# Matmul order and the sharing of a low part in a recommendation tower

## The edit

At (0,0) the split passes of the unit before, (1,3), go ahead of the pairs and the whole part; at other units the order stays. (1,1) has 2560 split columns instead of 2304. GpSimd's part of (1,0) is 1792 columns instead of 1536, and it waits until VectorE has made the low part of the half-turn. The gathers read their indices from the full table of them, without the copy.

```diff
-SPLIT_COLS = {(0, 0): 4 * BANK, (1, 0): 5 * BANK, (1, 1): 9 * BANK // 2, (1, 2): 9 * BANK // 2, (1, 3): 5 * BANK}
+SPLIT_COLS = {(0, 0): 4 * BANK, (1, 0): 5 * BANK, (1, 1): 5 * BANK, (1, 2): 9 * BANK // 2, (1, 3): 5 * BANK}
-FAR_COLS = {(1, 0): 3 * BANK, (1, 3): 7 * BANK // 2}
+FAR_COLS = {(1, 0): 7 * BANK // 2, (1, 3): 7 * BANK // 2}
...
-            def pick(k, g):
-
-                nc.gpsimd.tensor_copy(idx_now[g][:, :], rows[:, bass.ds(k * 4, 4)]).then_inc(idx_ready, 1)
-
...
-                    pool.wait_ge(idx_ready, k + 1)
-                if last == 4 and c + 1 < NB:
-                    wait(pool, gather_done[1 - g], (nth_of(c + 1, j, 2) - 1) * 64)
-                    pick(k + 1, 1 - g)
...
-                        in_offset=bass.IndirectOffsetOnAxis(ap=idx_now[g][:, s:s + 1], axis=0),
+                        in_offset=bass.IndirectOffsetOnAxis(ap=rows[:, 4 * k + s:4 * k + s + 1], axis=0),
...
                 if is_far(c, (1, 0)):
+                    if c + 2 < NB:
+                        pool.wait_ge(turn_lo_ready, at(c + 2, j) - DIRECT + 1)
                     far_low(at(c, j), *slots(c, 1), (1, 0))
...
+                    def split_before():
+
+                        kb, far = (k - 1, is_far(c - 1, before[0])) if pos == 0 else (k, is_far(c, before[0]))
+                        split_part(before[0], index - 1, before[2], before[3], before[1],
+                                   fars(kb, before[0]) if far else None)
+
+                    if before and x[0] == 0:
+                        split_before()
                     if x[0] == 0 and c + 1 < DIRECT:
                         pairs(c + 1, acc, start=True)
                     elif x[0] == 0:
...
                     whole_part(x, index, slot, sslot, acc)
-                    if before:
-                        kb, far = (k - 1, is_far(c - 1, before[0])) if pos == 0 else (k, is_far(c, before[0]))
-                        split_part(before[0], index - 1, before[2], before[3], before[1],
-                                   fars(kb, before[0]) if far else None)
+                    if before and x[0] == 1:
+                        split_before()
                     before = x, acc, slot, sslot
```

More of the change, by code:

```diff
@@ L125, in build_tower @@
         rows = sb("rows", [P, NB * 4], i32)
-        idx_now = [sb(f"idx_now{g}", [P, 4], i32) for g in range(2)]
         gathered = [sb(f"gathered{g}", [P, 4 * D]) for g in range(2)]
@@ L194, in build_tower @@
         rows_ready = sem("rows_ready")
-        idx_ready = sem("idx_ready")
         gather_done = [sem(f"gather_done{g}") for g in range(2)]
@@ L439, in _ @@
             pool.wait_ge(rows_ready, 1)
-            pick(0, 0)
             gather(0, None)
```

## The computation

```python
e = jnp.stack([tbl_f[ids[:, f]] for f in range(32)], axis=1)   # (1024, 32, 64)
def cin(h, x0, W, b):                                          # W: (128, H * 32)
    z = jnp.einsum('bhd,bmd->bhmd', h, x0).reshape(bsz, H * M, d)
    return relu(jnp.einsum('bcd,oc->bod', z, W) + b[None, :, None])
out0 = cin(e, e, W0, b0)
out1 = cin(out0[:, :64], e, W1, b1)
z = concat([out0[:, 64:], out1], axis=1).sum(-1)
h = relu(concat([z, dense_ctx], 1) @ W_top1 + b_top1)
y = relu(h @ W_top2 + b_top2) @ W_top3
```

## Where the time went without the edit

| what | value |
|---|---|
| time, median of 3 runs | 2095.55 us (2094.05 to 2095.7) |
| profiled execution | 2095.21 us, span 2093.4 us |
| TensorE matmul busy | 2055.0 us, 98% |
| VectorE busy | 2027.9 us, 97% |
| ScalarE busy | 1590.7 us, 76% |
| GpSimd busy | 1329.1 us, 63% |
| granted TensorE clock | 0.997 |
| GpSimd's copy of indices | 64 of 1120 ns |

### Profiler output for the unedited kernel

How to read it: one execution, slowest core, us unless ns; L and a number is a source line. 1 busy time by engine, 2 the same in 40 slices (tenths; PEclk the granted TensorE clock), 3 DMA queues, 4 the chain that set the end, 5 groups by cost and what they waited for, 6 DMA issues and landing times.

```text
span 2093.4 us, 23482 instructions
## 1 busy us (share of the span) xinstructions
PE 2055.0 (98%) x7116; PEld 1311.5 (63%) x7116; DVE 2027.9 (97%) x784; ACT 1590.7 (76%) x4938; POOL 1329.1 (63%) x450
## 2 busy tenths in 40 slices
PE   3999999999999999999999999999999999999999
PEld 1666666666666666666666666666666666666664
DVE  4999999999999999999999999999999999999992
ACT  2778778778778778778778778778778778778774
POOL 4667667667667667667667667667667667666210
PEclk9999999999999999999999999999999999999999
DMA  6787677777677677677777677777776677677640
GB/s 192 181 198 163 173 188 161 173 188 161 172 190 160 172 188 161 173 189 161 173 188 160 173 189 159 174 190 156 175 190 157 174 191 156 174 191 157 165 89 1
DMA packets 163520, 351.98 MB, mean 168 GB/s; under 512 B 24609, under 2 KB 84769, under 8 KB 163266
## 3 DMA queue, kind: packets, MB, share of 16 engines
q1 hardware_dynamic: 155202, 342.09, 68.1%
q0 software_dynamic: 8192, 8.40, 1.6%
HBM read 187.34 MB, written 12.59 MB: 96 GB/s over the span
## 4 chain that ended last, share of the span: by engine, by line
PE 92%; DVE 3%; issue 2%; DMA 1%; ACT 1%; POOL 1%; SPq 0%; DVEq 0%; POOLq 0%; ACTq 0%
PE out L594 89%; DVE prods L491 2%; PE out L667 1%; DVE low L518 1%; DMA gathered<-table,idx_now 1%; PE out L714 1%; POOL gathered L427 1%; DMA hid<-act 0%; ACT out L801 0%; PE out L703 0%; PE out L717 0%; PE out L696 0%; PE spare L703 0%; PE spare L696 0%; ACT prod_hi L763 0%
## 5 line engine op out<-in xcount | busy, mean ns | idle before, releaser
L594 PE MATMUL out<-prods,w_sb 128*128 128x512 f32 (+1 forms) x2304 | 998.9, 574 | 33.3 <-DVE prods L499 21.2
L436 POOL TENSOR_TENSOR low<-prods,prod_hi 128x1536 fp32r<-128x1536 f32 x125 | 474.3, 3794 | 605.6 <-ACT prod_hi L763 605.6
L491 DVE TENSOR_TENSOR prods<-rot,hid 128x4096 f32<-128x4096 f32 x193 | 851.2, 4410 | 5.2 <-DMA hid<-act 5.2
L427 POOL DMA_INDIRECT gathered<-table,idx_now x256 | 785.7, 3069 | 60.0 <-issue 53.0
L594 PEld LDWEIGHTS out<-prods,w_sb 128*128 128x128 f32 x2304 | 433.2, 190 | 433.0 <-issue 361.3
L518 DVE TENSOR_TENSOR low<-prods,prod_hi 128x2304 fp32r<-128x2304 f32 (+3 forms) x320 | 630.8, 1972 | 2.1 <-ACT prod_hi L765 2.0
L765 ACT CAST prod_hi<-prods 128x2304 fp32r<-128x2304 f32 (+3 forms) x320 | 515.9, 1612 | 139.3 <-PE out L594 103.9
L594 PE MATMUL out<-prod_hi,w_hi 128*128 128x512 f32 (+1 forms) x1536 | 616.7, 469 | 3.0 <-DVE low L518 2.8
L491 DVE TENSOR_TENSOR prods<-rot,spare 128x4096 f32<-128x4096 f32 x126 | 555.2, 4406 | 5.4 <-ACT spare L777 5.4
L594 PE MATMUL out<-low,w_hi 128*128 128x512 f32 (+1 forms) x1536 | 489.3, 386 | 0.0
L763 ACT CAST prod_hi<-prods 128x1536 fp32r<-128x1536 f32 x125 | 197.2, 1578 | 302.9 <-PE out L594 300.2
(11 more groups left out here) (54 smaller groups left out, 513.6 us busy)
## 6 DMA issues: line engine op xcount, KB each, us to landing
rot<-xs SPq DMA_DIRECT2D x256, 512.0 KB, 7.3
hid<-act SPq DMA_DIRECT2D x128, 512.0 KB, 7.8
hid<-act SPq DMA_DIRECT2D x256, 256.0 KB, 7.7
base<-xs SPq DMA_DIRECT2D x64, 512.0 KB, 6.3
xs<-gathered SPq DMA_DIRECT2D x64, 128.0 KB, 7.0
stack<-turn_hi SPq DMA_DIRECT2D x124, 64.0 KB
stack<-turn_lo SPq DMA_DIRECT2D x124, 64.0 KB
gathered<-table,idx_now POOLq DMA_INDIRECT x256, 7.5
```

The source lines that it names most:

```text
L427: nc.gpsimd.indirect_dma_start(out=gathered[g][:, s * D:(s + 1) * D], out_offset=None, in_=table, in_offset=bass.IndirectOffsetOnAxis(ap=i ...
L436: nc.gpsimd.tensor_tensor(low_prod[sslot][:, c], split_prod[sslot][:, c], prod_hi[slot][:, c].bitcast(fp32), ALU.subtract).then_inc(far_lo ...
L491: nc.vector.tensor_tensor(prod[sslot], tiles[:, :, :], factor.to_broadcast([P, NT, N]), ALU.mult).then_inc(prod_ready, 1)
L594: return nc.tensor.matmul(acc[:, at_col:at_col + z.shape[-1]], w, z, start=start, stop=stop)
```

## A guess before measuring

The prediction took TensorE's loop over ScalarE and GpSimd as the bound: 31.43 + 0.52 - 0.26 - 0.09 = 31.60 us a block. Over about 60 blocks that is 10 us more: 2104 us, range 2085 to 2111.

## Timing with the edit

New time over old: 1.0295, so slower.

The changed kernel takes 2156.83 us (median of 4 runs, 2156.42 to 2157.58) against 2095.26 us of the kernel before on the same chip: 1.0295 times as long, 95% interval 1.0277 to 1.0313. That is 61.6 us more. The granted TensorE clock is 0.998 against 0.997, so the clock has no part in it.

The account below looks back on a forecast made before the run.

Parts of the forecast that it names:

- the loop: Before the split passes of (1,3): TensorE waits on ScalarE, then GpSimd, idling 0.52 us a block; faster VectorE can't shorten it.
- with 0.05 us to wake and 0.1 us of exposed weight load it resumes: At the split passes of (1,3): TensorE goes on at 1023.78, after GpSimd's end at 1023.63, 0.52 us idle.
- VectorE's 31.23 us a block: VectorE's need after the change; decides if GpSimd ends some 0.35 us earlier: 0.20 us less a block, 2083 us; faster 0.25.
- the parts said to lie off the path: GpSimd's longer part of (1,0), its hold and the indices in place: claimed off the path, with no term in the sum.
- the half bank: TensorE's half bank going from four passes to three: 0.43 us out, 0.34 us in, some 0.09 us gained a block.

## Looking back

### Why the prediction was right in direction and too small

**Main cause.** The kernel became 61.6 us slower (2156.83 against 2095.26 us) because TensorE now needs the low part of (1,3) as soon as the split passes of (1,2) are done. That low part is made by two engines that take turns: GpSimd subtracts 1792 columns until 1020.65 us, VectorE's 768 columns get through after that and end at 1021.46, and TensorE's first matmul starts near 1021.62 (an estimate: its weight load starts at 1021.52, and the row of this matmul is 0.50 us long where the others of its kind have 0.40). By its own work TensorE would have been there at 1020.28 (the whole part of (1,3) starts at 1014.55 and takes 5.73 us together with the split passes of (1,2), as before). It idles 1.34 us in each block (the profile's 1.08 counts from a modelled end), where the pairs and the whole part of (0,0) stood before and only 0.26 us were idle. 1.34 - 0.26 - 0.09 is 1.0 us, and the block grew from 31.43 to 32.43 us; about 61 blocks make 61 us.

**Right in part: the loop.** The forecast said that the moved split passes lose their cover, and that the chain over ScalarE (1.69 us) and GpSimd (4.08 us) starts at TensorE itself, so that a faster VectorE can't shorten it. Both durations came out the same, and with (1,1) back at 2304 columns, 0.27 us less for VectorE, the kernel was no faster (2161.48 us). Giving GpSimd 256 columns of (1,3) fewer and moving the split passes of (0,0) ahead of the whole part of (1,0) as well took 29 us off (2127.45 us), so this chain, with VectorE's columns at its end, is one of the limits.

**The step that failed: "with 0.05 us to wake and 0.1 us of exposed weight load it resumes".** The forecast had TensorE go on 0.15 us after GpSimd; it was 0.97 us. The split passes of (1,3) also need the 768 columns of the low part that VectorE makes, and the sum had no term for them. In the kernel before they were already the later of the two:

```profile
1023.75 0.94 DVE L518 TENSOR_TENSOR low<-prods,prod_hi 128x768 fp32r<-128x768 f32 x1
```

They ended at 1024.69, 1.06 us after GpSimd's part (1023.63); the pairs and the whole part of (0,0) hid it. Coming earlier does not get them done beside GpSimd: a VectorE subtraction of 768 columns that met one of GpSimd's grew until 0.81 us behind GpSimd's end, to 1.42 us with (1,1) back at 2304 columns, to 2.07 us with the split passes of (0,0) moved ahead and to 2.00 us for (1,0) with the old order. In the changed kernel itself it is stretched only from 0.95 to 1.08 us, because VectorE's product before it ends just ahead of GpSimd; why VectorE is no earlier is told below, under the second limit. The missing 0.82 us times 61 blocks is 50 us, nearly the whole gap between 2104 and 2157 us. VectorE's products that read one operand from PSUM (`spare`) aren't held up: they took 4.41 us beside GpSimd's subtraction, and 4.41 us with only gathers beside them.

The Trainium skill, "SBUF — State Buffer", section "Who interferes with whom", states that a VectorE instruction with two SBUF inputs contends with a GpSimd instruction that reads SBUF, and that the order of issue decides which of the two is blocked. This case's traces agree: 0.28 us of VectorE became 3.51 us behind GpSimd's subtraction, which had begun 0.53 us earlier, when the order alone was changed.

**Wrong: VectorE's 31.23 us a block.** The forecast let the low part of (1,0) shrink from 1.42 to 0.95 us and laid the excess at GpSimd's index copy. (1,0) did come down to 0.98 us, but the low part of (1,3) rose from 0.95 to 1.08, and VectorE's time without its wait was 32.43 - 0.95 = 31.48 us. Nor was it the copy: with the order alone changed, the copy ran for 1.24 us beside a low part of 1024 columns that took 1.22 us, the same as the 1.22 us of 1024 columns with no copy in the kernel. The 1.42 us of the kernel before fit the last 0.33 us of GpSimd's subtraction (to 1004.80, VectorE from 1004.47):

```profile
1001.29 3.51 POOL L436 TENSOR_TENSOR low<-prods,prod_hi 128x1536 fp32r<-128x1536 f32 x1 [7.18 <-ACT prod_hi L763]
...
1004.47 1.42 DVE L518 TENSOR_TENSOR low<-prods,prod_hi 128x1024 fp32r<-128x1024 f32 x1
```

VectorE ends 1.09 us after GpSimd, as 1024 columns did (1.08 us) with GpSimd's part of (1,3) at 1536 columns and the split passes of (0,0) moved ahead; that pairing is read from the traces and was not tried alone.

**Wrong: the parts said to lie off the path.** With the old order and all else of the change kept, the kernel took 2146.53 us: GpSimd's 1792 columns of (1,0) end after VectorE's part has begun and stretch it to 2.00 us. With the new order alone it took 2226.75 us: without the hold GpSimd gets ahead of the half-turn, which then takes 3.51 us in every second block of the stretch read. In the changed kernel, with the new order and the hold together, the 768 columns of (1,0) take 0.98 us instead of 2.00; the price is paid at (1,3). The hold and the indices in place were not tried by themselves.

**Right: the half bank.** With (1,1) back at 2304 columns the kernel took 2161.48 us, 0.08 us a block more; 0.09 was forecast. The 95% intervals of the two kernels overlap, so this is weak support.

**A second limit of nearly the same length.** VectorE's product of (1,2) must wait for the split passes of (0,0), and so VectorE can't be further ahead when it comes to its columns of (1,3). The loop is 19.30 us of VectorE (1002.16 to 1021.46), 12.78 us of TensorE (1021.62 to 1034.40) and 0.36 us of hand-overs. Without the 0.13 us of stretch it would be 32.31 us, so either limit would come close to the measured time without the other. Opening this loop alone, with the split passes of (0,0) moved ahead, changed nothing (2157.85 us): VectorE came earlier and was held up for longer. Giving GpSimd 256 columns of (1,3) fewer shortens only the other loop and gives VectorE 0.27 us more in this one, and the kernel took 2167.48 us; both edits together gave 2127.45 us. The forecast didn't name this limit.

What stays open is how fast the kernel would be with no collision at all, for instance with the subtraction's operand in PSUM; that was not tried.

### What to carry to other kernels

When a consumer needs pieces from two engines, take the later of the two ends, and check in the timeline whether their instructions run side by side or one behind the other: a held-up instruction showed here as a longer one, with no idle time before it. Before a waiting piece of work is moved forward, follow its inputs back to where the same engine released them; that loop, with every hand-over, is the new length of the block. Where two loops are within a few tenths of a per cent, an experiment on one of them shows nothing or the opposite.

### What the hardware showed that was not expected

- VectorE's subtraction of 128 columns took 0.28 us alone and 3.51 us behind GpSimd's; one of 768 columns took 0.95 us and up to 2.07 us. The columns of waits show 0.0 for both.
- The hold-up goes both ways. GpSimd's copy of four columns took 0.24 us beside VectorE's product from PSUM and 1.24 us beside VectorE's subtraction, and ended 0.04 us after it.
